# Six weight buffers and a five-row tail in the scored attentions, with part of the relu on ScalarE

**Profiler page.** One profiled execution on the slowest core, in us unless ns is written; L12 is line 12 of the kernel. 1 busy time (PEld: TensorE's weight loads), 2 busy tenths in 40 slices (PEclk: granted clock), 3 DMA queues, 4 the chain that ended last, 5 costly groups with the idle time before them and its releaser, 6 DMA issues.

```text
span 593.5 us, 9988 instructions
## 1 busy us (share of the span) xinstructions
PE 485.1 (82%) x3459; PEld 398.9 (67%) x3459; DVE 331.4 (56%) x984; ACT 186.2 (31%) x447; POOL 154.9 (26%) x252
## 2 busy tenths in 40 slices
PE   1638979999999989999889998988998458777770
PEld 0538948899878979889467777945895435444440
DVE  3847685633467669676844366076668654333333
ACT  3923035345324050240336623024503203222222
POOL 5910030000030000000300013045202047777770
PEclk9999998999989999999979989978999559999995
DMA  8920000101010000000001100085000101111104
GB/s 303 315 54 2 1 0 11 28 27 37 10 27 2 1 1 1 1 1 1 1 0 29 28 1 1 0 272 153 1 1 35 64 10 32 34 37 46 32 11 144
DMA packets 22687, 26.05 MB, mean 44 GB/s; under 512 B 5194, under 2 KB 18194, under 8 KB 22644
## 3 DMA queue, kind: packets, MB, share of 16 engines
q1 hardware_dynamic: 19124, 21.19, 11.0%
q0 software_dynamic: 3232, 4.09, 2.6%
q10 hardware_dynamic: 288, 0.20, 0.2%
HBM read 22.86 MB, written 4.56 MB: 46 GB/s over the span
## 4 chain that ended last, share of the span: by engine, by line
PE 57%; DVE 14%; DMA 10%; ACT 7%; issue 6%; POOL 5%; POOLq 0%; SPq 0%; DVEq 0%; ACTq 0%
PE ps L676 18%; PE ps L801 9%; DMA prob<-x_rows,prob 5%; PE ps L712 4%; PE ps L593 3%; DMA hp<-in_adj 3%; PE ps L884 3%; PE ps L757 2%; PE ps L783 2%; PE ps L758 2%; PE ps L759 2%; POOL y_rows L557 2%; PE ps L610 2%; PE ps L647 2%; DVE prob L1251 2%
## 5 line engine op out<-in xcount | busy, mean ns | idle before, releaser
L676 PE MATMUL ps<-wh_rest,prob 128*128 128x129 f32 x1210 | 138.3, 276 | 0.9
L676 PEld LDWEIGHTS ps<-wh_rest,prob 128*128 128x128 f32 x1210 | 136.3, 192 | 2.9 <-ACT wh_rest L1030 1.6
L1256 DVE SCALAR_TENSOR_TENSOR prob<-ps,factors,maskT 128x1408 f32<-128x1408 f32 x50 | 81.4, 1678 | 10.9 <-PE ps L676 10.9
L508 POOL TENSOR_SCALAR var_eps<-moments 128x4 f32<-128x4 f32 (+1 forms) x27 | 5.7, 211 | 284.1 <-DVE moments L1184 283.6
L1336 DVE SCALAR_TENSOR_TENSOR x<-ps,disp,x 128x128 f32<-128x128 f32 (+1 forms) x154 | 42.5, 343 | 55.1 <-PE ps L801 55.0
L1070 ACT ACTIVATE w_in<-ps,w_exp 128x512 f32<-128x512 f32 (+1 forms) x84 | 49.5, 635 | 47.0 <-PE ps L759 40.2
L801 PE MATMUL ps<-w_exp,w_in 128*128 128x128 f32 (+1 forms) x484 | 59.6, 284 | 0.0
L801 PEld LDWEIGHTS ps<-w_exp,w_in 128*128 128x128 f32 (+1 forms) x484 | 57.8, 196 | 0.3
L1034 ACT ACTIVATE hp_exp<-hp 128x384 f32<-128x384 f32 (+1 forms) x20 | 9.9, 497 | 140.2 <-DVE hp L1266 140.2
L552 POOL DMA_INDIRECT prob<-x_rows,prob x37 | 37.9, 1024 | 31.9 <-DVE prob L1453 20.9
L593 PE MATMUL ps<-maskT,ident_h 128*128 128x512 bf16 x184 | 44.4, 396 | 1.3 <-DVE moments L1184 1.3
(11 more groups left out here) (230 smaller groups left out, 763.7 us busy)
## 6 DMA issues: line engine op xcount, KB each, us to landing
prob<-in_adj SPq DMA_DIRECT2D x8, 677.0 KB, 9.0
w_in<-in_L_ffn_w SPq DMA_DIRECT2D x2, 2048.0 KB, 12.4
w_exp<-in_L_ffn_W SPq DMA_DIRECT2D x16, 128.0 KB, 2.1
w_exp<-in_L_ffn_expert_w SPq DMA_DIRECT2D x18, 64.0 KB, 1.8
x_rows<-xn SPq DMA_DIRECT2D x4, 256.0 KB, 2.4
hp<-in_adj SPq DMA_DIRECT2D x1, 677.0 KB
hp_exp<-in_adj SPq DMA_DIRECT2D x1, 677.0 KB, 12.9
x<-in_x SPq DMA_DIRECT2D x1, 640.0 KB
```

The source lines that it names most:

```text
L676: m = pe.matmul(ps[:, bank, (t - t0) * AW:(t - t0 + 1) * AW], prob[j % PROBS_AHEAD][:, cols(t)], wh_scaled[:, j, :], start=first and t == ...
L1256: dve.scalar_tensor_tensor(prob[j % PROBS_AHEAD][:], base_rows, factors[:, 1, j:j + 1], maskT[:, j, :], ALU.max, ALU.mult).then_inc(prob_m ...
```

**Starting point.**

| | us |
|---|---|
| median of 3 runs | 594.91 (594.03 to 596.68) |
| the profiled execution, its own time | 595.2 |
| its span in the profile | 593.5 |
| PE busy | 485.1 (82%) |
| DVE busy | 331.4 (56%) |
| ACT busy | 186.2 (31%) |
| attention products (L676), PE busy | 138.3, 1210 instructions |
| weight rows (L1256), DVE busy | 81.4, 50 instructions, 1678 ns each, 10.9 idle before them |

**Computes.**

```python
x = x + gnn0(layernorm(x), adj)          # G0, slope 0.2
x = x + experts0(layernorm(x))           # F0, 8 experts, top 2
h = layernorm(x) @ W0                    # G1a, G1b, G1c, slope 0.01
for W, a in ((W1, a1), (W2, a2), (W3, a3)):
    h = gat(h, adj, W, a)
x = x + h
x = x + experts1(layernorm(x))           # F1, 6 experts, top 2
x = x + plain_attention(layernorm(x))    # G2, equal weights over the neighbours
x = x + linear(layernorm(x))             # F2
x = x + gnn3(layernorm(x), adj)          # G3, slope 0.2
x = x + experts3(layernorm(x))           # F3, 16 experts, top 2

def gat(h, adj, W, a):
    Wh = h @ W
    f1, f2 = Wh @ a[:128], Wh @ a[128:]
    e = leaky_relu(f1 + f2.T, slope)
    att = softmax(where(adj > 0, e, -9e15), axis=1)
    return elu(att @ Wh)
```

**Patch.** The weight rows get six buffers instead of four (the buffer of slot rows and one spare buffer are lent to them); the tail, multiplied bank by bank, has five sources instead of three; relu of the first three banks is computed by ScalarE from `hp`, behind the exponential, and that of the last bank stays on VectorE, with a semaphore of its own. A small constant (`full_tiles`) moves to memory of its own, since its old place is now a weight buffer.

```diff
--- before.py
+++ after.py
@@ -41,8 +41,8 @@
 BANK = 512
 AW = D + 1
 VW = D + 2
-TAIL = 3
-PROBS_AHEAD = 4
+TAIL = 5
+PROBS_AHEAD = 6
 SLOTS = 3
 
 
@@ -123,9 +123,11 @@
         exponents = sb("exponents", [P, 2, NT])
         factors = sb("factors", [P, 2, NT])
         node_scale = sb("node_scale", [P, NT])
-        prob = [sb(f"prob{b}", [P, NP]) for b in range(PROBS_AHEAD)]
+        prob = [sb(f"prob{b}", [P, NP]) for b in range(PROBS_AHEAD - 2)]
         low = prob[2:4]
         slot_rows_buf = sb("slot_rows", [P, NP])
+        spare = [sb(f"spare{b}", [P, NP]) for b in range(2)]
+        prob += [slot_rows_buf, spare[1]]
         count_junk = slot_rows_buf[:, 0:NP // 2].bitcast(BF16)[:, 0:N]
         inv_sum = sb("inv_sum", [P, NT])
         hp = sb("hp", [P, NT, D])
@@ -140,7 +142,7 @@
         gate_b_more = sb("gate_b_more", [P, 8])
         router_w1 = sb("router_w1", [P, 64])
         router_b1 = sb("router_b1", [64, 1])
-        spare = [sb(f"spare{b}", [P, NP]) for b in range(2)]
+        full_tiles = sb("full_tiles", [P, MOES[2][0], NT])
         wh_rest = sb("wh_rest", [P, NT, AW])
         router_h = spare[0][0:64, :]
         logits = sb("logits", [P, NT, 16])
@@ -193,7 +195,6 @@
         lower_e = words(spare[0], 1006, E3 * E3).rearrange("p (a b) -> p a b", b=E3)
         iota_q = words(spare[0], 1262, TILES)
         slot_cols = halves_of(spare[1], 0, 2 * PICKS * TILES).rearrange("p (v j q) -> p v j q", v=2, q=TILES)
-        full_tiles = words(spare[1], 814, E3 * NT).rearrange("p (e k) -> p e k", k=NT)
         over = words(spare[1], 990, E3 * NT).rearrange("p (e k) -> p e k", k=NT)
         wr = wh_rest[:, :, :].rearrange("p t w -> p (t w)")
         tile_cmp = wh[:, :, :].rearrange("p t w -> p (t w)")[:, 0:TILES * E3].rearrange("p (q e) -> p q e", e=E3)
@@ -293,6 +294,7 @@
         wh_scaled_made = sem("wh_scaled_made")
         base_spread = sem("base_spread")
         relu_made = sem("relu_made")
+        last_relu_made = sem("last_relu_made")
         prob_made = sem("prob_made")
         prob_used = sem("prob_used")
         att_made = sem("att_made")
@@ -540,7 +542,7 @@
                                    pattern=[[1, E3], [-1, E3]], channel_multiplier=0)
                 pool.iota(iota_s, pattern=[[1, P]], base=0, channel_multiplier=0, allow_small_or_imprecise_dtypes=True)
                 pool.iota(iota_q, pattern=[[1, TILES]], base=0, channel_multiplier=0, allow_small_or_imprecise_dtypes=True)
-                pool.iota(full_tiles, pattern=[[0, E3], [P, NT]], base=0, channel_multiplier=0,
+                pool.iota(full_tiles[:], pattern=[[0, E3], [P, NT]], base=0, channel_multiplier=0,
                           allow_small_or_imprecise_dtypes=True)
                 pool.iota(slot_vals[:, 0], pattern=[[-P, 2], [0, NT], [0, TILES]], base=2 * P, channel_multiplier=-1,
                           allow_small_or_imprecise_dtypes=True)
@@ -1032,6 +1034,8 @@
                 for b, t0, n in GROUPS:
                     act.wait_ge(hp_made, NG * g + b + 1)
                     act.activation(hp_exp[:, t0:t0 + n, :], hp[:, t0:t0 + n, :], ACT.Exp).then_inc(hp_exp_made, 1)
+                    if b < NG - 1:
+                        act.activation(xn[:, t0:t0 + n, :], hp[:, t0:t0 + n, :], ACT.Relu).then_inc(relu_made, 1)
 
             def mixture(f):
                 E, kind = MOES[f]
@@ -1264,13 +1268,17 @@
                     inv = inv_sum[:, t0:t0 + n]
                     link(dve.reciprocal(inv, acc[:, :, 0]))
                     dve.tensor_tensor(hp[:, t0:t0 + n, :], acc[:, :, 1:AW], each(inv, D), ALU.mult).then_inc(hp_made, 1)
-                    dve.scalar_tensor_tensor(xn[:, t0:t0 + n, :], acc[:, :, 1:AW], 0.0, each(inv, D),
-                                             ALU.max, ALU.mult).then_inc(relu_made, 1)
+                    if b == NG - 1:
+                        dve.scalar_tensor_tensor(xn[:, t0:t0 + n, :], acc[:, :, 1:AW], 0.0, each(inv, D),
+                                                 ALU.max, ALU.mult).then_inc(last_relu_made, 1)
 
                 def elu(b):
 
                     _, t0, n = GROUPS[b]
-                    dve.wait_ge(relu_made, NG * a + b + 1)
+                    if b < NG - 1:
+                        dve.wait_ge(relu_made, (NG - 1) * a + b + 1)
+                    else:
+                        dve.wait_ge(last_relu_made, a + 1)
                     dve.wait_ge(hp_exp_made, NG * a + b + 1)
                     dve.scalar_tensor_tensor(hp[:, t0:t0 + n, :], hp_exp[:, t0:t0 + n, :], -1.0, xn[:, t0:t0 + n, :],
                                              ALU.add, ALU.min).then_inc(elu_made, 1)
@@ -1429,7 +1437,7 @@
                 dve.tensor_tensor(top_w[:, :, 0], top[:, :, 1], top[:, :, 0], ALU.subtract).then_inc(top_diff_made, 1)
                 dve.wait_ge(route_consts_made, 1)
                 dve.wait_ge(totals_made, 1)
-                link(dve.tensor_tensor(over, each(ps[:, 1, 0:E], NT), full_tiles, ALU.is_gt))
+                link(dve.tensor_tensor(over, each(ps[:, 1, 0:E], NT), full_tiles[:], ALU.is_gt))
                 link(dve.reduce_sum(n_tiles, over, AX_X))
                 link(dve.tensor_tensor(tiles_before, n_tiles.unsqueeze(1).to_broadcast([P, E, E]), lower_e, ALU.mult))
                 link(dve.reduce_sum(first_tile, tiles_before, AX_X))
```

**Predicted.** TensorE was taken to set the pace in the attentions until its last bank, VectorE to limit the end where a normalisation follows. Net 1.55 us three times, 4.6 us, off 594.9 gave 590.3 us, range 588.8 to 592.8.

**Effect.** New time over old: 0.9876, so faster.

The changed kernel takes 588.24 us (median, 586.08 to 591.66), the kernel before 596.57 us in the same comparison (592.94 to 597.19). The ratio is 0.9876, 95% interval 0.9852 to 0.9900: faster by 1.2%, or 7.4 us of 596.6. Forecast were 4.6 us, to 590.3 us within 588.8 to 592.8; the median lies 0.6 us under that range.

What follows compares the result with a forecast made beforehand.

Steps and rivals of the forecast that it cites:

- G1a and G1b: Ends of these two attentions: bank 2's elu ends when TensorE's last bank does, so nothing gained, nothing lost.
- The main cause: End of an attention: five rows in the tail end bank 1 2.2 us earlier, when VectorE is idle.
- The ends of G0, G1c and G3: Attentions followed by a normalisation, VectorE the limit at their end: net about 1.55 us less each, 4.6 us in all.
- The loss by ScalarE's relu: Ends of G0, G1c and G3: relu behind the exponential costs about 0.2 us, and about 0.45 us more in bank 2.
- No stall in the deeper tail: G1b's last weight row, needed near 239.4, is ready at 238.4 with six buffers: no stall, 1 us to spare.
- Relu after an exponential without a gap: On ScalarE, relu straight after an exponential starts without a gap, so no function switch has to be paid.
- The rest of the sum: Kernel time apart from the ends of G0, G1c and G3: no change counted, only 4.6 us taken off 594.9.
- The range: Whole kernel: 588.8 to 592.8 us, widened because the last stage's gathers and scatters wander by about a microsecond.

**Why the prediction was right, and where it was off.**

The prediction gave 4.6 us less, 590.3 us within 588.8 to 592.8; measured were 7.4 us less by the ratio, and a median of 588.24 us, 0.6 us under the range. The direction and the mechanism at the ends of the attentions held; the size fell short by 2.8 us, partly by the step on G1a and G1b and partly by what lies outside the attentions.

- **The main cause.** With five source tiles multiplied bank by bank instead of three, the second bank is complete 2.24 us sooner before TensorE's end, and VectorE, which was the last to finish an attention, starts its closing work while it would otherwise be idle. This was forecast as 2.2 us. With the tail put back to three sources and everything else of the change kept, the kernel took 596.17 us, a ratio of 0.9995 to the kernel before: the whole gain hangs on the tail. The tail alone shows it too: with six buffers and all of relu on VectorE the ratio was 0.9996 with three sources in the tail and 0.9813 with five, and the five attentions took 180.33 and 173.07 us.
- **The ends of G0, G1c and G3**, where VectorE finishes last, were put at 1.55 us each, 4.6 in all; they gave 1.70, 1.72 and 1.72, 5.1 in all. The loss by ScalarE's relu was put at 0.65 us of the 2.2; it was 0.53, measured by putting relu back on VectorE (33.33 us instead of 33.86 from G0's first weight row to its last statistics). So the part of the change that moves relu costs 1.6 us in the attentions; without it the ratio was 0.9813 (0.9778 to 0.9849), below the 0.9876 (0.9852 to 0.9900) of the whole change.
- **G1a and G1b** were said to gain nothing. This step missed: they gave 0.31 and 0.29 us. That the elu of bank 2 ends just when the last bank is ready was read as a tie; in fact VectorE held the last bank back, since TensorE waited 0.27 us for the elu of bank 1 ahead of its first transposes, with products of the last bank still to do. With the longer tail that wait is gone.
- **No stall in the deeper tail**: held. The six buffers let VectorE run ahead, and bank 0 is taken up 1.67 us after the last weight row's end, an idle time ended by TensorE. Buffers alone changed nothing (ratio 0.9996), so they are what makes the tail of five possible and no gain of their own.
- **Relu after an exponential without a gap**: held; in every bank the relu starts within 0.45 us of the exponential's start, overlapping it. The Trainium skill, "ScalarE: Activation LUTs", section "Table sets: the hidden batching unit", says that relu stands in every table set, so no load is needed; the trace agrees, with 0.0 us idle before the 15 relus in the list of groups of the kernel after:

```profile
L1038 ACT ACTIVATE xn<-hp 128x384 f32<-128x384 f32 x15 | 7.6, 507 | 0.0
```

- **The rest of the sum** was taken as unchanged. This step missed. The attentions explain 5.74 us of the 7.4; the other 1.7 us lie outside them. The largest gain there in the traces goes with TensorE's clock: from G1c's last statistics to G2's first product (F1) the kernel took 72.33 us before and 69.25 us after, the granted clock at the head of F1 was 0.80 before and 1.00 after, and TensorE stood idle for 2.44 us before it and for 0.72 us after. That such idle time can be worth something was shown on the kernel before, with its attentions untouched: 8 more dummy products (whose result nobody reads) in each of F0, F1 and F3 gave a ratio of 0.9908, and its trace had F1 shorter by 2.9 us and the way to the last stage's routing by 1.6 us.
- **The range** was widened by about a microsecond for the gathers and scatters of the last stage. From the routing's first maximum to the end the eight traces take 127.4 to 128.8 us, so that is about right; but the rest of the span, attentions aside, goes from 410.2 to 413.4 us, which the range left out.

What stays open is what makes up the 1.7 us. The idle time ahead of F1 doesn't settle it, as the traces of all eight kernels show. The 22 products of G0's values stand ahead of everything that the change touches, and their column shows TensorE at two rates:

| kernel | TensorE idle ahead of F1, us | F1, us | G2 and F2, us | 22 products of G0's values, us | span less the attentions, us |
|---|---|---|---|---|---|
| before | 2.44 | 72.33 | 56.79 | 2.69 | 413.15 |
| before, six buffers | 2.44 | 72.32 | 55.37 | 2.69 | 411.07 |
| before, relu on ScalarE | 2.96 | 70.08 | 56.88 | 4.38 | 413.42 |
| before, more dummy products | 0.72 | 69.42 | 56.71 | 2.69 | 410.75 |
| changed | 0.72 | 69.25 | 58.17 | 4.79 | 412.89 |
| changed, tail of three | 2.97 | 70.25 | 55.39 | 4.81 | 410.61 |
| changed, relu on VectorE | 0.21 | 70.77 | 55.39 | 2.69 | 410.23 |
| changed, fewer dummy products | 2.46 | 70.33 | 55.42 | 4.87 | 413.37 |

With 2.4 to 3.0 us of idle time F1 takes 70.1 to 72.3 us, with 0.2 to 0.7 us 69.3 to 70.8 us. With dummy products taken out of the changed kernel F1 lost 1.1 us in the trace, yet the ratio was 0.9833 (0.9801 to 0.9864), not higher than 0.9876. So the 3.1 us by which F1 differs between before and after are not the price of the idle time alone, and the profiled executions of the two kernels differ outside the attentions by only 0.3 us in all, since the changed one had slower products ahead of G0 (2.4 us) and took 1.4 us longer in G2 and F2. Executions of one kernel differ by as much: those of six buffers alone go from 592.77 to 599.00 us. The attentions of kernels with the same tail and relu, in contrast, agree within 0.02 us in total, so the 5.74 us are firm. The Trainium skill, "TensorE: Matmul & The Clock Gate", Part 1, says that the point at which the clock changes varies between runs of one kernel. The low stretches at other places in these traces are in keeping with that, though none of the traces repeats the same kernel.

**What to carry to other kernels.**

When one engine ends a stage late, look for what lets it begin its closing work sooner: completing results one by one at the end cost the producer nothing here (TensorE's last product in G1c ended 28.41 us after the first weight row both times), and of the 2.2 us by which the second bank came sooner all but half a microsecond was used. Taking work off the late engine helps only if that engine isn't then left waiting for the result: relu on ScalarE took 0.55 us a bank off VectorE and cost 0.53 us in each of three attentions. Idle time of an engine that runs ahead of the one that sets the pace was worth nothing: ending it with two more buffers gave a ratio of 0.9996. Dummy products for TensorE's clock should be checked again whenever the stage ahead of them changes length; eight more at three places gave 0.9908. And an effect on the clock should not be read from one trace of each kernel.

**What the runs showed of the hardware.**

- Products that fill idle time off the critical path made the kernel before 0.9% faster (ratio 0.9908, 0.9876 to 0.9940); it was already running 24 of them at each of those places.
- The 22 products of G0's values (L647 before, L649 after) took 2.69 us before and 4.79 us in the profile after. They stand ahead of all that the change touches. Before, then after, with some of the mask products ahead of them (bf16):

```profile
30.79 1.35 PE L605 MATMUL ps<-ident_h,w_in 128*128 128x128 bf16 x11 [1.07 <-DVE w_in L1530]
...
42.26 0.94 PE L605 MATMUL ps<-ident_h,mask_last 128*128 128x128 bf16 x11
44.23 2.69 PE L647 MATMUL ps<-w_gat,inT 128*128 128x130 f32 x22 [1.03 <-issue]
```

```profile
42.62 1.33 PE L607 MATMUL ps<-ident_h,mask_last 128*128 128x128 bf16 x11
44.98 4.79 PE L649 MATMUL ps<-w_gat,inT 128*128 128x130 f32 x22 [1.03 <-issue]
```

- The granted clock does not show this. The window of the 22 products reads 1.00 after, but the trace holds no record of the clock ahead of 59.67 us (before: 53.15 us), and a stretch without a record reads 1.00:

```profile
44.98:49.77 4.79, 4.79 (x22) 4.60 (x22) 0.00 (x0) 1.49 (x3) 0.00 (x0) 1.00 0.00 0
```

- The lengths of the products do show it: 11 bf16 products took 1.35 us at 30.79 us (1.36 us in the trace after), then 0.94 us at 42.26 us before but still 1.33 us at 42.62 us after. So TensorE left its first, slower rate ahead of the 22 products before and at their end or behind them after, an estimate from these rows.
- In the traces of the four kernels with relu on ScalarE the 22 products took 4.38 to 4.87 us, in those of the four with relu on VectorE 2.69 us. That parting is shown by eight traces, one for each kernel; its cause is open, and chance is not ruled out. If it went with the kernel, the two kernels with relu on ScalarE and a tail of three would carry it on top of attentions 2.8 us longer, some 5 us over the kernel before, unless they gained elsewhere; their ratios were 0.9995 and 1.0008.
- One execution's time outside the attentions wanders by more than most parts of this change are worth: 410.2 to 413.4 us over the eight traces.
